# Recommendation tower: pair products in four parts between wider matmuls, and another order of the last turn

### What does this kernel compute?

```python
e = jnp.stack([tbl_f[ids[:, f]] for f in range(26)], axis=1)      # 2048 x 26 x 128
all_vecs = jnp.concatenate([dense[:, None, :], e], axis=1)        # 27 vectors a sample
interactions = jnp.einsum('bnd,bmd->bnm', all_vecs, all_vecs)
z = jnp.concatenate([dense, interactions[:, rows, cols]], axis=1) # 351 pairs, n < m
h = jnp.concatenate([z, dense], axis=1)                           # 607 columns
h = jnp.maximum(h @ W_top1 + b_top1, 0.0)                         # 512
h = jnp.maximum(h @ W_top2 + b_top2, 0.0)                         # 256
y = h @ W_top3
```

### What does the change do?

The products of a tile are worked in four parts of 32 samples instead of two of 64. Between the parts stand halves of layer 1, of layer 2 or of a look-up. In the turns of the loop the first two transposes of the second tile come ahead of the first tile's products. In the last turn the second tile's transposes come ahead of the first tile's pairs, the second bank of layer 1 is put into another bank of PSUM (`row_ps`, whose row numbers are no longer wanted), its dense part is worked earlier, and 30 matmuls whose result is not used stand around the last transposes of pairs. ScalarE's and VectorE's orders follow.

```diff
-    HALF = Q // 2
+    QUARTER = Q // 4
+        def h1_bank(turn, bank):
+            return row_ps[:, :].rearrange("p (o b) -> p o b", b=UB) if turn == TURNS - 1 and bank == 1 else h1_ps[:, :, :]
             else:
-                USERS += [("X", turn, 0)] + [("T", turn, k) for k in range(n, 2 * n)] + [("X", turn, 1)]
+                USERS += [("T", turn, k) for k in range(n, 2 * n)] + [("X", turn, 0), ("X", turn, 1)]
...
-                for j in range(half * HALF, (half + 1) * HALF):
+                for j in range(part * QUARTER, (part + 1) * QUARTER):
...
+            def keep_running(n):
+
+                for _ in range(n):
+                    nc.tensor.matmul(h2_ps[:, 0, :], w2_hi[:, 0, 0:P], h1_hi[:, 0, :], start=True, stop=True)
...
             for turn in range(1, TURNS - 1):
...
                 look_ups(turn)
-                layer1(turn - 1, 1)
                 n = len(groups_in(turn))
-                gram(turn, 0, 0)
                 transpose_group(turn, n)
                 transpose_group(turn, n + 1)
+                gram(turn, 0, 0)
+                layer1_dense(turn - 1, 1)
+                layer1_pairs_of(turn - 1, 2)
                 gram(turn, 0, 1)
+                layer1_pairs_of(turn - 1, 3)
+                gram(turn, 0, 2)
                 for k in range(n + 2, 2 * n):
                     transpose_group(turn, k)
-                look_up(turn + 1, 0)
+                gram(turn, 0, 3)
+                look_up_one(turn + 1, 0, 0)
                 gram(turn, 1, 0)
-                layer2(turn - 1)
+                look_up_one(turn + 1, 0, 1)
                 gram(turn, 1, 1)
+                layer2_from(turn - 1, 0)
+                gram(turn, 1, 2)
+                layer2_from(turn - 1, 1)
+                gram(turn, 1, 3)
                 tile_pairs(turn, 0)
                 layer3(turn - 1)
 
             turn = TURNS - 1
             look_ups(turn)
-            layer1(turn - 1, 1)
             n = len(groups_in(turn))
+            layer1_dense(turn - 1, 1)
+            layer1_pairs_of(turn - 1, 2)
             gram(turn, 0, 0)
-            layer2(turn - 1)
+            layer1_pairs_of(turn - 1, 3)
             gram(turn, 0, 1)
-            layer3(turn - 1)
-            tile_pairs(turn, 0)
+            layer2_from(turn - 1, 0)
+            gram(turn, 0, 2)
+            layer2_from(turn - 1, 1)
+            gram(turn, 0, 3)
             for k in range(n, 2 * n):
                 transpose_group(turn, k)
+            layer3(turn - 1)
             gram(turn, 1, 0)
             layer1_dense(turn, 0)
             gram(turn, 1, 1)
+            layer1_dense(turn, 1)
+            gram(turn, 1, 2)
+            tile_pairs(turn, 0)
+            gram(turn, 1, 3)
+            pe.wait_ge(y_kept, turn)
+            keep_running(20)
             tile_pairs(turn, 1)
+            keep_running(10)
             layer1_pairs(turn, 0)
-            layer1(turn, 1)
+            layer1_pairs(turn, 1)
             layer2(turn)
             layer3(turn)
```

More of the change, by code:

```diff
@@ L359, in look_up @@
             def look_up(turn, group):
[L360 to L379, removed]
@@ new lines, in look_up, with look_up_one @@
+                look_up_one(turn, group, 0)
+                look_up_one(turn, group, 1)
+            def look_up_one(turn, group, i):
+                if i == 0:
+                    wait_bank(pe, "M", turn, group)
+                    if turn == 0 or turn == LATE and group == MG - 1:
+                        pe.wait_ge(hi_ready, 2 * group + 2)
+                        pe.wait_ge(lo_ready, 2 * group + 2)
+                m = 2 * group + i
+                half = bank_of("M", turn, group)[:, i * UB:(i + 1) * UB]
+                for c in range(STEPS[group]):
+                    part, at = divmod(c, STEPS[group] // 2)
+                    n = made_by(turn, group, i, part)
+                    if at == 0:
+                        pe.wait_ge(selected, n + 1)
+                    chosen = select[:, n % SELECT_RING, at, :]
+                    nc.tensor.matmul(half, table_hi[m][:, c, :], chosen, start=c == 0 and i == 0, stop=False,
+                                     skip_group_check=True)
+                    last = nc.tensor.matmul(half, table_lo[m][:, c, :], chosen, start=False,
+                                            stop=c == STEPS[group] - 1, skip_group_check=True)
+                    if at == STEPS[group] // 2 - 1:
+                        last.then_inc(select_used, 1)
@@ L393, in transpose_group, with gram @@
                 last.then_inc(vec_made, 1)
-            def gram(turn, u, half):
-                if half == 0:
+            def gram(turn, u, part):
+                if part == 0:
                     wait_kept(pe, turn, (u + 1) * len(groups_in(turn)) - 1)
@@ L407, in gram @@
                                                 start=True, stop=True)
-                if half == 1:
+                if part == 3:
                     last.then_inc(gram_made, 1)
@@ L429, in layer1_dense @@
                     pe.wait_ge(dense_low, turn + 1)
-                if turn > 0 or bank > 0:
+                if turn == TURNS - 1 and bank == 1:
+                    pe.wait_ge(selected, made_by(TURNS, 0, 0, 0))
+                elif turn > 0 or bank > 0:
                     pe.wait_ge(h1_high, turn * BANKS1 + bank)
@@ L434, in layer1_dense @@
                     rows_o = slice(o * P, (o + 1) * P)
-                    products(h1_ps[:, o % 2, :], w1s_hi[:, rows_o], w1s_lo[:, rows_o], dense_hi[:, :], dense_lo[:, :],
+                    products(h1_bank(turn, bank)[:, o % 2, :], w1s_hi[:, rows_o], w1s_lo[:, rows_o], dense_hi[:, :], dense_lo[:, :],
                              o % 2 == 0, False)
@@ L442, in layer1_pairs, with layer1_pairs_of @@
             def layer1_pairs(turn, bank):
-                if bank == 0:
+                layer1_pairs_of(turn, 2 * bank)
+                layer1_pairs_of(turn, 2 * bank + 1)
+            def layer1_pairs_of(turn, o):
+                if o == 0:
                     pe.wait_ge(pairs_high, (turn + 1) * U)
                     pe.wait_ge(pairs_low, (turn + 1) * U)
-                for o in (2 * bank, 2 * bank + 1):
-                    rows_o = slice(o * P, (o + 1) * P)
-                    for c in range(NC):
-                        last = products(h1_ps[:, o % 2, :], w1p_hi[:, c, rows_o], w1p_lo[:, c, rows_o],
-                                        pairs_hi[:, c, :], pairs_lo[:, c, :], False, c == NC - 1)
@@ L451, in layer1_pairs @@
[L451 to L465, removed]
+                rows_o = slice(o * P, (o + 1) * P)
@@ new lines, in layer1_pairs_of, with layer2, layer2_from @@
+                for c in range(NC):
+                    last = products(h1_bank(turn, o // 2)[:, o % 2, :], w1p_hi[:, c, rows_o], w1p_lo[:, c, rows_o],
+                                    pairs_hi[:, c, :], pairs_lo[:, c, :], False, c == NC - 1)
+                if o % 2 == 1:
+                    last.then_inc(h1_made, 1)
+            def layer2(turn):
+                layer2_from(turn, 0)
+                layer2_from(turn, 1)
+            def layer2_from(turn, bank):
+                if turn > 0 and bank == 0:
+                    pe.wait_ge(y_kept, turn)
+                pe.wait_ge(h1_high, turn * BANKS1 + bank + 1)
+                pe.wait_ge(h1_low, turn * BANKS1 + bank + 1)
+                for o in range(C2):
+                    rows_o = slice(o * P, (o + 1) * P)
+                    for c in (2 * bank, 2 * bank + 1):
+                        last = products(h2_ps[:, o, :], w2_hi[:, c, rows_o], w2_lo[:, c, rows_o], h1_hi[:, c, :],
+                                        h1_lo[:, c, :], c == 0 and o == 0, c == C1 - 1)
+                    if bank == BANKS1 - 1:
+                        last.then_inc(h2_made, 1)
@@ L495, in _ @@
             gram(0, 0, 0)
+            gram(0, 0, 1)
             transpose_group(0, n)
             transpose_group(0, n + 1)
-            gram(0, 0, 1)
+            gram(0, 0, 2)
+            gram(0, 0, 3)
             for k in range(n + 2, 2 * n):
                 transpose_group(0, k)
-            look_up(1, 0)
+            look_up_one(1, 0, 0)
             gram(0, 1, 0)
             gram(0, 1, 1)
+            look_up_one(1, 0, 1)
+            gram(0, 1, 2)
+            gram(0, 1, 3)
             tile_pairs(0, 0)
@@ L598, in relu1 @@
                 two = slice(2 * bank, 2 * bank + 2)
-                nc.scalar.activation(h1_hi[:, two, :], h1_ps[:, :, :], ACT.Relu).then_inc(h1_high, 1)
+                nc.scalar.activation(h1_hi[:, two, :], h1_bank(turn, bank), ACT.Relu).then_inc(h1_high, 1)
             def relu2(turn):
@@ L650, in _ @@
                 n = len(groups_in(turn))
+                keep_group(turn, n)
+                keep_group(turn, n + 1)
                 relu1(turn - 1, 1)
                 raise_dense(turn)
-                for k in range(n, 2 * n):
+                for k in range(n + 2, 2 * n):
                     keep_group(turn, k)
```

(10 more changed lines are left out.)

### What did one profiled run look like?

The page is one execution under the profiler, slowest core; times in us unless marked ns, Lnnn a source line. Parts: engine busy times, 40 slices in busy tenths (PEclk is TensorE's granted clock), DMA queues, the critical chain, the costliest instruction groups (busy, mean ns, idle before and its releaser), DMA issues.

```text
span 584.8 us, 13708 instructions
## 1 busy us (share of the span) xinstructions
PE 400.6 (69%) x6272; PEld 359.7 (62%) x6272; DVE 258.4 (44%) x256; ACT 115.5 (20%) x191; POOL 261.5 (45%) x280
## 2 busy tenths in 40 slices
PE   0523746798569946696469864599556984679866
PEld 0413636697459935595369863489456983569755
DVE  6423804794138704093046740447022970417230
ACT  2220214222004210122013120033110320012211
POOL 6775655264543655246551635606552365510000
PEclk9955956798679976699578976789757995769988
DMA  8994222123111231111220321202211123100000
GB/s 202 240 235 108 58 56 64 41 77 77 41 51 38 61 84 42 42 41 50 82 55 12 82 72 37 64 2 64 80 39 45 45 61 86 41 17 1 2 3 2
DMA packets 18080, 36.55 MB, mean 63 GB/s; under 512 B 5638, under 2 KB 7310, under 8 KB 18022
## 3 DMA queue, kind: packets, MB, share of 16 engines
q0 software_dynamic: 8704, 17.84, 12.3%
q1 hardware_dynamic: 9302, 17.82, 11.7%
q10 hardware_dynamic: 16, 0.01, 0.0%
HBM read 35.64 MB, written 0.01 MB: 61 GB/s over the span
## 4 chain that ended last, share of the span: by engine, by line
PE 64%; issue 27%; DVE 6%; ACT 2%; DMA 1%; SPq 0%; ACTq 0%; DVEq 0%
PE gram_ps L406 15%; PE vec_ps L374 14%; PE vec_ps L376 13%; PE vec_ps L391 7%; PE h_ps L422 5%; PE h_ps L424 5%; PE h_ps L423 5%; DVE select L708 2%; DVE table_lo L696 1%; PE h_ps L470 1%; ACT vecs L574 1%; PE vec_ps L416 1%; DMA ids<-ids_matrix 1%; DVE gram_b L759 1%; DVE h_lo L727 0%
## 5 line engine op out<-in xcount | busy, mean ns | idle before, releaser
L352 POOL DMA_INDIRECT rows<-tbl,index x272 | 260.6, 958 | 252.2 <-PE vec_ps L391 169.1
L708 DVE TENSOR_TENSOR select<-ids,row_ps 125x1024 fp32r<-125x1024 int32 (+1 forms) x144 | 179.1, 1302 | 46.9 <-remote 21.1
L374 PE MATMUL vec_ps<-select,table_hi 125*128 125x256 f32 x624 | 167.4, 305 | 37.9 <-issue 20.7
L406 PE MATMUL gram_ps<-vecs 128*27 128x27 f32 x4096 | 88.1, 211 | 125.5 <-issue 123.1
L376 PE MATMUL vec_ps<-select,table_lo 125*128 125x256 f32 x624 | 161.8, 295 | 2.7 <-issue 2.7
L406 PEld LDWEIGHTS gram_ps<-vecs 128*27 128x27 f32 x4096 | 65.7, 122 | 150.0 <-issue 144.0
L374 PEld LDWEIGHTS vec_ps<-select,table_hi 125*128 125x128 f32 x624 | 127.0, 204 | 44.7 <-issue 38.3
L376 PEld LDWEIGHTS vec_ps<-select,table_lo 125*128 125x128 f32 x624 | 127.3, 204 | 4.6 <-issue 4.6
L759 DVE STREAM_TRANSPOSE gram_b<-gram_ps 128x864 f32<-128x864 f32 x16 | 17.3, 1083 | 204.0 <-PE gram_ps L406 204.0
L590 ACT COPY vecs<-vec_ps 128x512 f32<-128x512 f32 (+1 forms) x69 | 44.1, 652 | 138.3 <-PE vec_ps L391 136.1
L391 PE MATMUL vec_ps<-ident,rows 128*128 128x128 f32 x272 | 52.9, 344 | 4.7 <-issue 4.2
(11 more groups left out here) (47 smaller groups left out, 263.9 us busy)
## 6 DMA issues: line engine op xcount, KB each, us to landing
ids<-ids_matrix SPq DMA_DIRECT2D x36, 240.0 KB
rows<-tbl,index POOLq DMA_INDIRECT x272
table_raw<-tbl SPq DMA_DIRECT2D x6, 480.0 KB
table_raw<-tbl SPq DMA_DIRECT2D x4, 600.0 KB
dense_t<-dense_by_dim SPq DMA_DIRECT2D x8, 128.0 KB
w1p<-w_pairs SPq DMA_DIRECT2D x1, 672.0 KB
ids<-ids_matrix SPq DMA_DIRECT2D x36, 10.0 KB
w2s<-w SPq DMA_DIRECT2D x1, 512.0 KB
```

The lines of the kernel that those rows point to most:

```text
L352: nc.gpsimd.indirect_dma_start(out=rows[r][:, v * D:(v + 1) * D], out_offset=None, in_=gather_tables[v][:, :], in_offset=bass.IndirectOffs ...
L374: nc.tensor.matmul(half, table_hi[m][:, c, :], chosen, start=c == 0 and i == 0, stop=False, skip_group_check=True)
L406: last = nc.tensor.matmul(gram_ps[q * Q:q * Q + NV, j * PITCH:j * PITCH + NV], mine, mine, start=True, stop=True)
L708: nc.vector.tensor_tensor(select[:, k % SELECT_RING, 0:half, :], ids[slot][:, i:i + 1, :].broadcast_to([KV, half, UB]), numbers, ALU.is_eq ...
```

### How long did it take before?

| | |
|---|---|
| time, median of 3 | 585.38 us (583.92 to 585.82) |
| profiled execution: time, span | 586.57 us, 584.8 us |
| TensorE busy | 400.6 us (69% of the span) |
| VectorE, ScalarE, GpSimd busy | 258.4, 115.5, 261.5 us |
| chain of waits, by engine | PE 64%, issue 27%, DVE 6% |
| products of the tiles (L406): busy, idle before | 88.1 us, 125.5 us, of which 123.1 us issue |
| mean granted clock of TensorE | 0.80 |

### What happened to the run time?

New time over old: 1.0511, so slower.

| | before | after |
|---|---|---|
| time, median | 585.62 us | 614.46 us |
| ratio to before (95% interval) | | 1.0511 (1.0489 to 1.0534) |
| span of the profiled execution | 584.8 us | 615.2 us |
| turns 1 to 6, from the end of turn 0's products to the end of turn 6's | 413.8 us | 446.3 us |
| behind them, last turn | 60.9 us | 55.7 us |

The kernel became 5.1% slower. The last turn gained 5.2 us, nearly the 6 us that were forecast, and the six turns of the loop lost 32.5 us where a gain of 5 us was forecast. (The rest of the 30.4 us between the spans is turn 0: 3.1 us longer.)

What follows compares the result with a forecast made beforehand. The prediction took TensorE, often waiting for instructions that arrive poorly while gathers are issued, to bound the kernel. From 585.4 us it took 5 us for the loop and 6 us for the last turn: 574 us, range 552 to 584.

Steps and rivals of the forecast that it cites:

- The last turn: Last turn, with no gathers behind it: four savings of 1.4, 1.4, 0.8 and 2.5 us, put at 6 us in all.
- What bounds the loop: Loop: TensorE sets the end but much of its time waits for instructions, which seem to arrive poorly while gathers are issued.
- what the stalls cost: Loop: about three TensorE stalls a turn during short products, one losing about 6 us; together 20 us a turn.
- The failed step: Loop: instruction number and gathers stay, a longer gather run stalls TensorE in wide work; gain about 1 us a turn, 5 us.
- The named way to the other side: Loop: joined gathers delay layer 1 and second release 2 us a turn, 12 us lost against 6 gained, 591 us; slower 0.09.
- the clock: Last turn: eighteen products of layer 1 at 0.21 us should take about 0.13 us each, saving 1.4 us.
- the wait for the bank: Last turn: layer 1's second half no longer waits about 1.4 us for the first half's bank.
- the dense products: Last turn: six dense products leave the tail, saving 0.8 us.

### Why was the prediction wrong?

**The main cause.** While GpSimd issues a run of gathers, TensorE gets a limited number of instructions through. The new order of the loop spends them on short products, leaves wide matmuls for afterwards, and puts a report that VectorE waits for into the run as well. Over the ten last gathers of turn 6 it was 80 to 82 matmuls, with about as many weight loads, in four kernels of different order. Before, these were a look-up of 32 wide matmuls and some 50 short products, and 9.3 us remained behind the last gather. After, they were a quarter of products (64 records) and half the look-up, and 13.2 us remained: 3.9 us of the 4.2 us by which turn 6 grew. Read in the same way from the traces, in us, turns 1 to 6 together:

| | before | after | after, last quarter of the first tile ahead of the last gathers | besides, whole look-up ahead of the second tile's products |
|---|---|---|---|---|
| turns 1 to 6 | 413.8 | 446.3 | 433.6 | 418.1 |
| from a turn's first gather to the start of its last run of gathers, sum | 255.1 | 260.4 | 263.5 | 259.3 |
| from the last gather's end to the end of the turn's products, sum | 53.6 | 80.6 | 65.2 | 53.8 |
| TensorE busy | 303.1 | 314.8 | 307.9 | 301.2 |
| granted clock | 0.80 | 0.77 | 0.79 | 0.80 |

Of the 32.5 us that six turns lost, 27.0 us lie behind the last gather. Two moves, which change neither the number of parts nor any matmul, took most of this back. The first lets the first tile's products be reported ahead of the last gathers (601.67 us, ratio 1.0326 against 1.0511): the loop became 12.7 us shorter. The second puts 16 wide matmuls in place of short ones among those that pass during the gathers (588.86 us, ratio 1.0123, 1.0041 to 1.0204): the loop became 15.5 us shorter, 11.4 us of it behind the last gather; the other 4.1 us lie ahead of it and were not followed up. With all gathers left out from the third tile on, the loop took 257.7 us in the new order and 260.3 us in the old one, so splitting costs nothing where there are no gathers.

**What bounds the loop: right.** The prediction held that TensorE's instructions get through poorly while gathers are issued, not that short matmuls outrun something of their own. Without the gathers the kernel after took 386.9 us and not 614.5 us, with the same matmuls, and most quarters of a tile took 0.74 us. The forecast of 20 us a turn for what the stalls cost was of the right size: without gathers the kernel before took 25.6 us less for a turn of the loop. It was right, too, that wide matmuls between the parts would not remove the stalls.

**The failed step.** The prediction held that the number of instructions and the gathers stay, that "TensorE then stalls in wide work instead", and from this it put the loop down as a gain of about 1 us a turn, 5 us in all, with no row behind that figure. Measured was a loss of 5.4 us a turn. The number that gets through during the gathers does stay. What it is worth does not: a short product takes about 0.01 us when TensorE is free (128 records in 1.27 us), a wide matmul 0.12 to 0.21 us, so exchanging 16 wide ones for short ones left 16 wide ones for the end of every turn, 1.9 us by the traces (11.4 us in six turns). The prediction counted instructions and not what each is worth later.

**What it left out: the held report.** TensorE's report that products are done is held during a run of gathers, and no term of the prediction has this. After, the last quarter of the first tile's products stood behind the transposes that let ten gathers go; its last record began at 539.64 us and VectorE could start at 548.30 us, 2.2 us behind the last gather. Before, the products were complete before the gathers began and VectorE started within 0.1 us. Undoing this alone gave about 11 us by the ratios, 12.7 us of the loop by the traces. The same late report put into the kernel before made it no slower (ratio 1.0011, 0.9975 to 1.0046): behind the last gathers it lost 10.4 us in six turns, and it got 14.5 us back because the gathers, released a quarter of products earlier, began sooner. So the lateness has a price, and it depends on the rest of the order.

**The named way to the other side: right in direction, wrong in cause.** It was that joined gathers delay the second release by 2 us a turn, 591 us in all. The last release came 0.9 us a turn later (255.1 to 260.4 us in the table), and in the kernel before the early transposes alone cost 2.6 us (ratio 1.0045, 1.0024 to 1.0066), 0.4 us a turn.

**The last turn: right in sum.** Forecast 6 us, measured 5.6 us with the new last turn alone (ratio 0.9906, 0.9862 to 0.9951); by the traces the stretch went from 60.9 to 55.7 us. There are no gathers in it. The terms of the forecast were not measured apart. Behind the last products the time fell from 20.7 to 16.0 us, 4.7 us, where three of the four terms (the clock, the wait for the bank, the dense products) had been put at 3.6 us; ahead of them only 0.5 us was gained. Nor was it tested what the unused matmuls cost or gave. The chain of waits of the kernel after shows the unused matmuls (L487) keeping TensorE occupied, the layer's wide matmuls at 0.12 us instead of 0.21, and the second bank (`row_ps`) going on with no wait between:

```profile
599.24 2.59 PE h_ps L487 x20
601.83 0.52 PE vec_ps L423 x3
602.35 1.19 PE h_ps L487 x10
...
605.74 0.12 PE h_ps L430
605.86 0.12 PE h_ps L431
605.98 0.12 PE row_ps L429
```

The granted clock of the last turn rose from 0.94 to 1.00.

**Open.** With both moves the kernel is still 1.2% above before although its last turn is over 5 us shorter, so by the ratio some 13 us remain in the loop and turn 0. The trace shows 5.3 us of them (4.3 us in the loop, 1.0 us ahead of it); it is that of the fastest of four runs. The early transposes explain 2.6 us; the rest was not isolated. Layer 1 behind the first quarter of products, in the first run of gathers, is the same kind of exchange and was not tried. The granted clock fell with the new order and came back with the two moves, as the table shows; what it costs by itself was not measured. Nor is it known by what path the gathers hold TensorE. The Trainium skill, in "Runtime: NRT & Kernel Launch", section "Instruction fetch mechanics", has instructions fetched in blocks of 16 KiB, 256 at a time, ahead of execution; the traces agree with the size (50 packets, 0.82 MB on the instruction queue in both kernels). The trace before speaks against this fetch as what the gathers stop. In the stall of turn 6 that began with the gather at 488.76 us and ended with a burst at 500.17 us, no instruction packet ran between 489 and 501 us; the packets of the gathers were the only ones, in 16.6% of the DMA engines' time. So the instructions of that burst had been fetched before, and TensorE stood still all the same. The view of the DMA queues for that stretch has this one line (packets, MB, share of time):

```profile
q0 software_dynamic: 256, 0.52, 16.6%
```

### What carries over to other kernels?

When one engine's activity slows another engine down, ask how many instructions get through meanwhile, and give those places to the ones that are long when run alone; the cheap ones can wait, since they cost little afterwards (here 0.01 us each against 0.12 us and more). Finish what other engines wait for before releasing the transfers, not behind the instruction that releases them. And an order that is better in the absence of the interference can be worse in its presence: leaving the transfers out in both orders told the two apart at once.

### What was not expected of the hardware?

- Indirect gathers issued back to back by GpSimd (one each 1.25 us, 204 in the loop) cost this kernel more than a third of its time: 614.5 us with them, 386.9 us without, with TensorE's work the same. TensorE was 81 us less busy and 149 us less idle without them. Before the change the kernel took 585.6 us with and 409.0 us without.
- Over the turn's last ten gathers TensorE got through 158 to 162 instructions (matmuls and weight loads) in 12.7 to 14.2 us in four kernels of different order, and fewer in two in which this run began about 2 us behind another; without gathers it did 1228 in 19.7 us.
- The number hardly grew with the length of the run. In the kernel before with the early transposes alone it was 74 to 76 matmuls during eight gathers (9.7 us), 76 to 83 during ten, 79 to 87 during fourteen (17.2 us) and 73 to 75 during sixteen (19.7 us). That may be why joining two runs cost so little: the gathers end sooner, and what did not pass runs at full speed behind them.
- TensorE's report of finished products that ended during a turn's last run of gathers arrived 1.7 to 2.2 us behind the end of the last gather, up to 11.3 us behind the products' last record (in the kernel after, up to 9.9 us). In such a wait the profile names the releaser "remote", not TensorE.
- With the gathers gone, the granted clock of the loop rose from 0.77 to 0.99 in the new order and from 0.80 to 0.99 in the old one.
